# Delta rule's triangular inversion in 32x32 diagonal tiles for 16 heads at a time, and a last expert sum on TensorE

**Profile.** The page is one execution under the profiler, slowest core; times in us unless marked ns, Lnnn a source line. Parts: engine busy times, 40 slices in busy tenths (PEclk is TensorE's granted clock), DMA queues, the critical chain, the costliest instruction groups (busy, mean ns, idle before and its releaser), DMA issues. The chain is left out here.

```text
span 4986.8 us, 59321 instructions
## 1 busy us (share of the span) xinstructions
PE 3605.3 (72%) x20608; PEld 2261.4 (45%) x20736; DVE 3099.4 (62%) x8314; ACT 1387.0 (28%) x3650; POOL 1633.8 (33%) x1494
## 2 busy tenths in 40 slices
PE   7788798858777789876777888884777778885000
PEld 3344687533333578633233377742333367752000
DVE  4734334148976765327977875507888776524788
ACT  2422333114412333212431333311441233321000
POOL 3120101015463431004555431102447342200776
PEclk9889788878788888787777888787879888887555
DMA  3211000125454331123446341121546442111888
GB/s 117 70 49 68 1 1 18 57 87 168 127 181 172 120 90 45 53 85 125 139 142 219 118 121 45 37 93 60 178 138 192 159 126 64 56 49 72 271 281 264
DMA packets 109269, 556.03 MB, mean 111 GB/s; under 512 B 22688, under 2 KB 23072, under 8 KB 101408
## 3 DMA queue, kind: packets, MB, share of 16 engines
q0 software_dynamic: 81920, 402.72, 26.3%
q1 hardware_dynamic: 20864, 143.08, 7.6%
q10 hardware_dynamic: 6176, 6.29, 0.4%
HBM read 542.32 MB, written 9.70 MB: 111 GB/s over the span
## 5 line engine op out<-in xcount | busy, mean ns | idle before, releaser
L1851 POOL DMA_INDIRECT ring<-experts_dram,idx x1024 | 1099.9, 1074 | 1420.3 <-DVE xr L1915 1013.6
L1915 DVE SCALAR_TENSOR_TENSOR xr<-ring,sum_w,xr 128x512 f32<-128x512 f32 x1024 | 821.1, 802 | 61.1 <-ACT sum_w L1876 53.2
L1887 DVE CUSTOM_DVE_ANT_0 ring<-ring,ht 128x256 f32<-128x256 f32 x1024 | 482.8, 472 | 94.6 <-DMA ring<-experts_dram,idx 89.2
L664 ACT ACTIVATE s_pre<-bank,s_ncs 128x128 f32<-128x128 f32 x1024 | 288.7, 372 | 274.8 <-PE bank L504 162.4
L1318 ACT COPY g_work<-bank 128x512 f32<-128x512 f32 x320 | 187.6, 586 | 489.9 <-PE bank L1248 320.5
L1513 DVE TENSOR_TENSOR g_work<-bank,level 128x512 f32<-128x512 f32 x256 | 174.2, 690 | 219.3 <-PE bank L1205 218.9
L1711 DVE MAX8 e_top<-bank 128x8 f32<-128x64 f32 x256 | 35.1, 216 | 425.2 <-PE bank L1659 425.2
L1205 PE MATMUL bank<-g_work 128*128 128x128 f32 x2048 | 295.7, 304 | 0.0
L1205 PEld LDWEIGHTS bank<-g_work 128*128 128x128 f32 x2048 | 276.2, 216 | 7.1 <-ACT g_work L1318 7.1
L1876 ACT ACTIVATE sum_w<-sum_zp 128x2 f32<-128x2 f32 x320 | 64.3, 201 | 582.7 <-DVE sum_zp L1894 582.3
L874 PE MATMUL bank<-slotC,f_f 128*128 128x512 bf16 x564 | 158.6, 437 | 79.2 <-POOL f_f L957 78.3
(11 more groups left out here) (331 smaller groups left out, 7682.2 us busy)
## 6 DMA issues: line engine op xcount, KB each, us to landing
ring<-experts_dram,idx POOLq DMA_INDIRECT x1024, 4.5
slotA<-w_xbc_dram SPq DMA_DIRECT2D x5, 2560.0 KB, 8.7
slotB<-w_z_dram SPq DMA_DIRECT2D x5, 2048.0 KB, 7.9
slotC<-w_o_dram SPq DMA_DIRECT2D x5, 2048.0 KB, 12.1
slotA<-w_qkv_dram SPq DMA_DIRECT2D x4, 2048.0 KB, 10.2
slotB<-w_qkv_dram SPq DMA_DIRECT2D x4, 2048.0 KB, 16.4
slotC<-w_z_dram SPq DMA_DIRECT2D x4, 2048.0 KB, 10.9
slotA<-w_o_dram SPq DMA_DIRECT2D x4, 2048.0 KB, 10.2
```

Of the source, the lines that this page charges most:

```text
L664: ins = A(lb[:, n % 2, j, :], o[:, j * P:(j + 1) * P], ACT.Exp, bias=ncs[:, t, h:h + 1])
L1851: self.nc.gpsimd.indirect_dma_start(out=self.s.rows[:, n % EBUF, i, :], out_offset=None, in_=self.d["experts"], in_offset=bass.IndirectOff ...
L1887: self.nc.vector.tensor_tensor_reduce(out=down, in0=down, in1=self.m.ht[:, t, :], scale=1.0, scalar=0.0, op0=ALU.mult, op1=ALU.add, accum_ ...
L1915: self.nc.vector.scalar_tensor_tensor(x, self.s.rows[:, n % EBUF, i, DP:], self.s.w[:, t, at:at + 1], x, ALU.mult, ALU.add).then_inc(self. ...
```

**Timings so far.**

| what | before |
|---|---|
| time, median of 3 runs (us) | 4988.49 (4986.02 to 4992.73) |
| profiled execution: time, span (us) | 4988.54, 4986.8 |
| mean granted TensorE clock, share of full | 0.804 |
| busy us: TensorE, VectorE, ScalarE, GpSimd | 3605.3, 3099.4, 1387.0, 1633.8 |
| chunk of the delta rule, 4213 to 4307 us: TensorE, VectorE, ScalarE busy; clock | 84.51, 54.68, 33.57 of 94; 0.86 |
| tail, 4800 to 4900 us: TensorE, VectorE, GpSimd busy; clock; DMA share | 0, 84.55, 78.37 of 100; 0.50; 0.86 |
| L448, f32 matmul pass of 512 columns, 320 of them (us) | 149.6 |

**Reference program.**

```python
def step(S_state, inp):                      # 16 heads, keys and values of 64
    q_t, k_t, v_t, g_t, beta_t = inp
    S_state = S_state * jnp.exp(g_t)[..., None, None]
    kv = jnp.einsum('bhkv,bhk->bhv', S_state, k_t)
    delta = (v_t - kv) * beta_t[..., None]
    S_state = S_state + k_t[..., None] * delta[..., None, :]
    o_t = jnp.einsum('bhkv,bhk->bhv', S_state, q_t)
    return (S_state, o_t)
...
# experts: 64 chosen for each token
de = down_embed[indices]
ue = up_embed[indices]
z = jnp.einsum('btd,bthkd->bthk', h, de)
z = act(z * jax.nn.softmax(sc, axis=-1))     # act is silu
out = jnp.einsum('bthk,bthkd->btd', z, ue)
```

**Modification.**

- Levels 0 to 4 of the inversion no longer use full tiles. They work on the four 32x32 diagonal tiles of each head, each product a 32x32 matmul on its own rows and columns of TensorE's array. Eight heads fill half a PSUM bank; all 16 heads go through the levels together, in two sides of eight. `X`, its transpose and `Y` are compact (128x512 for all heads). Transposes between levels are replaced by building the transpose with the same products. At the front of a chunk all four groups' decay and key products are made, and the first four pieces of the chunk before lie between them.
- Level 6 takes its block from a tile `W`, and ScalarE puts the 32x32 tiles in place after level 4.
- In the steps of the expert sum that take the gate from Exp, ScalarE adds the 1, instead of VectorE.
- In the last batch's sum the weighted add is a matmul with a diagonal matrix of weights that ScalarE makes; it accumulates in PSUM. The first gathers of a sum are started while the experts are still being chosen.
- In the diff below the removed lines of the long replaced parts (the levels on each engine, `last_sum`) are left out; they stand in the kernel above.
- The counts of expert steps in each level change with it (`LEVEL_STEPS`), 33 before and 32 after for a batch.

```diff
...
-LEVELS, DENSE = 7, 5
+LEVELS, DENSE, SB = 7, 5, 32
...
-LEVEL_STEPS = [[1] * 12, [1] * 9 + [0] * 3, [1, 0, 0, 1, 0, 1, 0, 0, 1, 1, 1, 0], [1, 0, 0, 1, 0, 1, 0, 0, 1, 0, 1, 0]]
+LEVEL_STEPS = [[1] * 10, [1, 0, 1, 1, 1, 0, 1, 1, 1, 1], [1, 0, 1, 0, 1, 0, 1, 1, 1, 1], [1, 0, 1, 0, 1, 0, 1, 1, 1, 1]]
...
-            experts(nc, d, b, m, sem, sb)
+            experts(nc, d, b, m, sem, sb, ExpertSum(nc, d, b, out, m, sem, range(0)))
             rewind(nc, [s for n, s in sems.items() if n not in once and not n.startswith("t_in")])
 
         batch(0, Rounding(nc, d, m, sem), None)
         with nc.Fori(1, BATCH) as b:
             before = ExpertSum(nc, d, b - 1, out, m, sem, {*range(MIX_SCAN, MIX_STEPS), *range(STEPS - NEG, STEPS)})
             batch(b, before, before)
-        last_sum(nc, ExpertSum(nc, d, BATCH - 1, out, m, sem, range(0)))
+        last_sum(nc, ExpertSum(nc, d, BATCH - 1, out, m, sem, range(0)), sb)
...
-        X, MT, Y = x4[0:2], x4[2:4], x4[4:6]
-        kk = [work[:, 6, i * 256:(i + 1) * 256].rearrange("p (h l) -> p h l", h=2) for i in range(2)]
-        kt = work[:, 7, 0:SEQ]
+        MT = x4[0:4]
+        kk = [work[:, 4, i * 256:(i + 1) * 256].rearrange("p (h l) -> p h l", h=2) for i in range(2)]
+        Xc, Yc, XTc = (work[:, i, 0:SEQ].rearrange("p (h l) -> p h l", h=NV) for i in range(5, 8))
+        W = sb("g_W", [P, NV, 2 * SB], F32, st)
...
                 for t in range(NT):
                     ts = slice(t * P, (t + 1) * P)
                     xt = XT[t % 2]
+                    for g in range(NG1):
...
+                        if t:
+                            state(t - 1, g)
+                    for q in range(2):
+                        pe.wait_ge(sem("g_MTI"), NG1 * t + 2 * q + 2)
+                        o = B.fill(pe, ("X", t, q, 0), 4 + q)
+                        for j in range(HH):
+                            g, i = (q * HH + j) // GH, j % GH
+                            for r in range(0, P, SB):
+                                mm = T.matmul(o[r:r + SB, j * SB:(j + 1) * SB], MT[g][r:r + SB, i, r:r + SB],
+                                              m.ident[r:r + SB, r:r + SB], start=True, stop=True)
+                        B.filled(("X", t, q, 0), mm)
+
+                    def below(q, lv):
+
+                        if lv == DENSE:
+                            pe.wait_ge(sem("g_X4"), 2 * t + q + 1)
+                        else:
+                            B.emptied(pe, ("X", t, q, lv - 1))
+                        o = B.fill(pe, ("Y", t, q, lv), q)
+                        for j in range(HH):
+                            h = q * HH + j
+                            g, i = h // GH, h % GH
+                            if lv < DENSE:
+                                for r in range(0, P, SB):
+                                    mm = T.matmul(o[r:r + SB, j * SB:(j + 1) * SB], MT[g][r:r + SB, i, r:r + SB],
+                                                  Xc[r:r + SB, h, :], start=True, stop=True)
+                            elif lv == DENSE:
+                                for r in range(0, P, 2 * SB):
+                                    mm = T.matmul(o[r + SB:r + 2 * SB, j * SB:(j + 1) * SB], MT[g][r:r + SB, i, r + SB:r + 2 * SB],
+                                                  Xc[r:r + SB, h, :], start=True, stop=True)
+                            else:
+                                mm = T.matmul(o[P // 2:P, j * P // 2:(j + 1) * P // 2], MT[g][0:P // 2, i, P // 2:P],
+                                              W[0:P // 2, h, :], start=True, stop=True)
+                        B.filled(("Y", t, q, lv), mm)
+
+                    def joined(q, lv):
+
+                        s = 2 ** lv
+                        o = B.fill(pe, ("XT", t, q, lv), 2 + q)
+                        left = Yc if lv == DENSE else W
+                        for j in range(HH):
+                            h = q * HH + j
+                            if lv < DENSE:
+                                for r in range(0, P, SB):
+                                    at, ident = slice(r, r + SB), m.ident[r:r + SB, r:r + SB]
+                                    mm = T.matmul(o[at, j * SB:(j + 1) * SB], (Yc if lv else Xc)[at, h, :], XTc[at, h, :] if lv else ident,
+                                                  start=True, stop=True)
+                                continue
+                            for r in range(0, P, 2 * s):
+                                mm = T.matmul(o[r:r + s, j * s:(j + 1) * s], left[r + s:r + 2 * s, h, 0:s],
+                                              xt[r + s:r + 2 * s, h // GH, h % GH, r + s:r + 2 * s], start=True, stop=True)
+                        B.filled(("XT", t, q, lv), mm)
+
+                    for lv in range(1, LEVELS):
+                        for q in range(2):
+                            below(q, lv)
+                            if lv == 1:
+                                joined(q, 0)
+                        if t:
+                            state(t - 1, NG1 + lv - 1)
+                        for q in range(2):
+                            B.emptied(pe, ("Y", t, q, lv))
+                            B.emptied(pe, ("XT", t, q, lv - 1))
+                            if lv >= DENSE:
+                                joined(q, lv)
+                            if lv < LEVELS - 1:
+                                o = B.fill(pe, ("X", t, q, lv), 4 + q)
+                                for j in range(HH):
+                                    h = q * HH + j
+                                    if lv < DENSE:
+                                        for r in range(0, P, SB):
+                                            mm = T.matmul(o[r:r + SB, j * SB:(j + 1) * SB], XTc[r:r + SB, h, :], Yc[r:r + SB, h, :],
+                                                          start=True, stop=True)
+                                    else:
+                                        mm = T.matmul(o[SB:2 * SB, j * SB:(j + 1) * SB], xt[SB:2 * SB, h // GH, h % GH, SB:2 * SB],
+                                                      Yc[SB:2 * SB, h, :], start=True, stop=True)
+                                B.filled(("X", t, q, lv), mm)
+                            if lv < DENSE:
+                                joined(q, lv)
+                    if t:
+                        for piece in range(NG1 + LEVELS - 1, PIECES):
+                            state(t - 1, piece)
                 for piece in range(PIECES):
...
+                act.wait_ge(sem("g_zero"), 1)
...
                 for t in range(NT):
+                    xt = XT[t % 2].rearrange("p g h l -> p (g h) l")
+                    for g in range(NG1):
+                        n = NG1 * t + g
+                        if before:
+                            before.act(act, LEVEL_STEPS[t][g])
+                        o = B.read(act, ("d", t, g))
+                        if n >= 2:
+                            B.emptied(act, ("kq", (n - 2) // NG1, (n - 2) % NG1, 1))
+                        for i in range(GH):
+                            h = GH * g + i
+                            ins = A(D[g % 2][:, i, :], o[:, i * P:(i + 1) * P], ACT.Exp, bias=ng[:, t, h:h + 1])
+                        B.empties(("d", t, g), ins)
+                        if t:
+                            state(t - 1, g)
+                    for lv in range(1, LEVELS):
+                        if before:
+                            before.act(act, LEVEL_STEPS[t][NG1 + lv - 1])
+                            if t == NT - 1 and lv == LEVELS - 1:
+                                before.rstd(act, range(NT - 1, NT))
+                        if lv == 1:
+                            for q in range(2):
+                                B.empties(("XT", t, q, 0), nc.scalar.copy(XTc[:, side(q), :], by_heads(B.read(act, ("XT", t, q, 0))[:, 0:HH * SB])))
+                        if t:
+                            state(t - 1, NG1 + lv - 1)
+                        for q in range(2):
+                            s = 2 ** lv
+                            if lv < DENSE:
+                                x = B.read(act, ("X", t, q, lv))
+                                ins = nc.scalar.copy(Xc[:, side(q), :], by_heads(x[:, 0:HH * SB]))
+                                if lv < DENSE - 1:
+                                    B.empties(("X", t, q, lv), ins)
+                                    o = B.read(act, ("XT", t, q, lv))
+                                    B.empties(("XT", t, q, lv), nc.scalar.copy(XTc[:, side(q), :], by_heads(o[:, 0:HH * SB])))
                                     continue
+                                ins.then_inc(sem("g_X4"), 1)
+                                o = B.read(act, ("XT", t, q, lv))
+                                if t >= 2:
+                                    B.read(act, ("u", t - 2, 1))
+                                for r in (SB, 3 * SB, 0, 2 * SB):
```

(202 more changed lines are left out.)

188 lines of the change are left out of this document (21 added, 167 removed).

**Forecast.** The prediction took TensorE's work to bound the delta rule, busy 84.51 of 94 us a chunk. From 4988 us it took 200 for the inversion, 20 for the tail and 12 for the gate: 4756 us, between 4640 and 4890.

**Effect.** The kernel now needs 2.0% more time.

The changed kernel takes 5085.71 us (median of 4 runs, 5083.08 to 5091.3) beside 4990.61 us for the kernel before: ratio 1.0197, 95% interval 1.0184 to 1.0210. The prediction was 4756 us. The profiled execution has a span of 5082.3 us, 95.5 us more than before.

A forecast was written before the change was run, and what follows sets the result against it.

The forecast's parts named there:

- the price of a small pass: Delta rule inversion: small-pass starts about 17 ns apart, 1,792 passes a chunk in 30 us, saving 17 us a chunk, 270 in all.
- What was set aside for waits: Delta rule: queueing at a chunk's front and less work to hide evacuations cut the 270 us gain to 200.
- The slower case that the prediction named: Sustained small passes at 32 ns cost 57 us a chunk against 47; with slow weighted adds, about 5170 us; any slower result 0.06.
- Its second half: Last batch's sum: with TensorE at the tail's clock of 0.50, weighted adds outlast the gathers by 50 us.
- The tail: Last batch's sum: eight gathers started early, about 11 us, and most of 12.1 us of GpSimd's waits for adds: 20 us gain.
- the floor of 1.34 us a gather: Last batch's sum: GpSimd's gathers, not the add that moves, set the time, 1.34 us each for 256 gathers.
- The gate: Expert sum steps: moving the gate's one takes roughly 0.2 us from VectorE in 192 steps; a third counts, 12 us gain.

**Why the prediction was wrong.**

**The main cause.** The new inversion asks TensorE for instructions faster than they arrive. It makes the 128x128 products of the first levels into 32x32 products. In float32 such a product is two passes, each a weight load and a matmul, 7,168 passes a batch, and TensorE starts one every 13 to 14 ns. But after each 256 instructions it stands still, and from one restart to the next it takes 3.8 us in the median (3.3 to 5.5 in batch 1): 30 ns a pass. In one batch 84 us of TensorE's idle time is of this kind, 309.5 us in the three largest lines over the run, beside a loss of 158.9 us in the delta rule's stage and 95 us in all.

The trace of the changed kernel shows the supplier: every one of the 47 stops in batch 1 ended 1.2 to 1.6 us after a packet of TensorE's instruction queue, 16 KB each, had ended. Three results agree. With every product streaming double columns from the same instructions, the restarts stayed 3.9 us apart in the median, TensorE's busy time for these passes grew by 28 us a batch, and the kernel took 5050.5 us, no longer than 5085.7. With half the instructions (bfloat16) it took 4691.2 us, and the stops still came after 127 or 128 passes, 4.0 us apart. With half the instructions and four times the columns, which gives back 35 of the 75 us of streaming a batch that bfloat16 saves, the restarts were 4.1 us apart and the kernel took 4656.9 us, not 5000.

The Trainium skill ("Runtime: NRT & Kernel Launch", "Instruction fetch mechanics") has the block of 256 instructions. It calls the cost of crossing a block mostly hidden; that agrees with the 128-wide products before, none of whose lines had more than 1.7 us of idle time on issue in batch 1, and not with the small passes.

**The step that failed: the price of a small pass.** The prediction took 17 ns a pass from sixteen 32x32 passes of the old kernel that lasted 0.44 us from first start to last end, and multiplied by 1,792 passes a chunk: 30 us in place of 47. Sixteen passes are 32 instructions, well inside one block of 256, and inside a block the pace held and was even better, 13 to 14 ns. Sustained, busy and idle time on issue of the 1,792 passes of a chunk come to 53 us (128.6 + 84.2 us a batch over four chunks), more than the 47 they replace. As busy time the sum was close: 59 us less in a batch for levels 0 to 4 (187.6 to 128.6) where 68 was forecast. But the refill added 84 us of standing still, which no row of busy time shows.

**What was set aside for waits** was not the trouble. The prediction took 70 us off its 270 for queueing at the front of a chunk and for evacuations with less work to hide them. All waits of TensorE other than the refill came out 5 us a batch shorter than before, though 11.3 us a batch ahead of the first inversion products were indeed waits for GpSimd's identity adds.

**A second step that was not in the sum: the clock.** The granted clock of the delta rule's stretch fell from 0.80 to 0.58, which means that TensorE ran much of it at 1.2 and not 2.4 GHz, and the rest of TensorE's work there, the same products as before, grew by 22 us a batch: 172.4 to 194.7 us. The products with u and R went from 36.3 to 56.7 us. Two runs say what goes with the clock. With wide matmuls put between the small ones the gaps vanished, TensorE was busy for 504 of 559 us, and the clock was still 0.56, so taking the gaps away did not bring it back. With double columns in the small products it rose to 0.75, 9 of the 22 us came back (185.4 us) and the kernel gained 0.7%, about 35 us, net of the work added. So the clock is the smaller cause: 22 us a batch beside 84, and with the clock at 0.75 the kernel was still 1.3% slower than before. Why double columns raise it and wide matmuls in between don't is open; no run gave the clock back without changing the passes too. The Trainium skill ("TensorE: Matmul & The Clock Gate", "Part 1: The HAM clock gate") describes a clock at half rate unless activity releases it. In this trace it stood at half rate for most of the stretch, although TensorE counts as busy for 70% of it.

**The account of one batch.** In batch 1, -59 us of passes, +84 us of waiting for instructions, +22 us on the rest of TensorE's work, and 5 us less of other waits give the 42 us that the stretch of the inversion grew.

**The slower case that the prediction named** had the right term and nearly the right size for the passes: small passes that don't keep the pace of a burst, at 32 ns, 57 us a chunk against 47, where 30 ns and 53 us were measured. It gave no reason for the slower pace. It got a chance of 0.06 together with every other way to be slower. Its second half, weighted adds on TensorE at a clock of 0.50 that outlast the gathers, which made up 50 us of it, did not happen: in the middle of the new tail the clock was 1.00. So it had the direction right by one of its two reasons.

**The tail** was read correctly and undersized: GpSimd's gathers are the floor, not the add that moved. The forecast was 20 us of gain; with the experts of the last batch it was 37.9. The eight early gathers account for about 11. The term that was mis-sized is the floor of 1.34 us a gather, which was taken to stay: from one gather to the next it now took 1.27 us where the old tail had 1.40, some 31 us over 248 gathers. A gather itself became shorter, median 957 ns for 1015, while VectorE's busy share in the tail fell from 84.55 to 42.9 of 100 us; that the one causes the other was not tested.

**The gate and the early start** (ScalarE adding the 1, and a sum's first gathers started while the experts are still chosen) were forecast at 12 us for the gate, and the stages brought 26.4 us over the three stretches of mixer and feed-forward; their shares were not parted. With the old inversion put back and all the rest of the change kept, the kernel took 4926.8 us, 1.1% less than before: these parts work as meant, and the new inversion outweighs them.

**What to carry to other kernels.**

Price small matmuls by instructions too, not only by columns: count weight loads and matmuls, two of each for a float32 product, and ask how long 256 of them last. Here TensorE waited for its own code when they lasted under 2 us, as the next 256 came 3.8 to 4.1 us later (medians of four kernels, float32 and bfloat16); with 5.5 us to run, it hardly waited. Take the pace of a pass from a stretch much longer than 128 passes. And where a change replaces wide products by small ones, look at the granted clock, since the rest of the stage's products pay for it.

**What was not expected of the hardware.**

- Idle time put to "issue" on TensorE, in gaps of mostly 1.0 to 2.7 us after every 127 or 128 passes, in float32 and in bfloat16, at a clock of 0.58 and of 0.75; in the changed kernel each ended 1.2 to 1.6 us after a packet of the instruction queue.
- Streaming each 32x32 product's columns twice made the kernel faster (5050.5 for 5085.7 us), and four times in bfloat16 no slower (4656.9 for 4691.2 us): the clock of the stretch rose from 0.58 to 0.75 and to 0.71.
- A 128x128 matmul of 256 bfloat16 columns between runs of 32x32 passes was in flight for 0.38 us, and the passes next to it took 61.5 us where they had taken 37.0, so filling in idle time this way cost 354 us.
